# Attention scores of the next tile issued behind its value projection instead of ahead of the attention products

### What does this kernel compute?

```python
def xattn(src, tgt, mask, ...):          # src: ctx (32,128,512), tgt: layernorm(x) (32,128,256)
    k, v = split((src @ W_src.T + b_src) * mask)     # 8 heads of 32
    q = (tgt @ W_tgt.T + b_tgt) * mask
    scores = q @ k.T / sqrt(32)                      # masked keys: -inf
    upd = softmax(scores) @ v
    return concat([tgt, upd]) @ W_out.T + b_out

def ffn(x):                                          # 256 -> 1024 -> 1024 -> 1024 -> 256
    h = silu(x @ w1.T * s1) * (x @ w2.T * s2)
    h = gelu(h @ h1.T * t1)
    h = gelu(h @ h2.T * t2)
    return h @ w3.T * s3

x = x + xattn(ctx, layernorm(x), mask, ...)
out = x + ffn(layernorm(x))
```

### What does the change do?

`scores(n)` moves out of `middle_part`, where it stood at step 8 ahead of `attend(a)`, to the end of `gates_part`, behind `project_v(n)`. `middle_part` no longer takes n. The other engines' programs are the same.

```diff
                     project_k(n, 1)
                     project_q(n)
                     project_v(n)
-
-            def middle_part(f, a, n, general):
+                    scores(n)
+
+            def middle_part(f, a, general):
 
                 ends = isinstance(f, int) and f >= TILES - 2
                 for q in range(4, 12):
-                    if q == 8 and n is not None:
-                        scores(n)
                     if q == 8 and a is not None:
                         attend(a)
                         out_proj(a)
...
             def tiles(general):
-                middle_part(0, 1, 2, general)
+                middle_part(0, 1, general)
                 with pe.Fori(1, TILES - 2) as i:
                     gates_part(i, i + 1, i + 2, general)
-                    middle_part(i, i + 1, i + 2, general)
+                    middle_part(i, i + 1, general)
```

More of the change, by code:

```diff
@@ L793, in tiles @@
             def tiles(general):
-                middle_part(0, 1, 2, general)
+                middle_part(0, 1, general)
                 with pe.Fori(1, TILES - 2) as i:
                     gates_part(i, i + 1, i + 2, general)
-                    middle_part(i, i + 1, i + 2, general)
+                    middle_part(i, i + 1, general)
                 gates_part(TILES - 2, TILES - 1, None, general)
-                middle_part(TILES - 2, TILES - 1, None, general)
+                middle_part(TILES - 2, TILES - 1, general)
                 gates_part(TILES - 1, None, None, general)
-                middle_part(TILES - 1, None, None, general)
+                middle_part(TILES - 1, None, general)
             pe.wait_ge(cleared, 1)
```

### Where does the old version spend its time?

The page is one execution under the profiler, slowest core; times in us unless marked ns, Lnnn a source line. Parts: engine busy times, 40 slices in busy tenths (PEclk is TensorE's granted clock), DMA queues, the critical chain, the costliest instruction groups (busy, mean ns, idle before and its releaser), DMA issues.

```text
span 911.1 us, 20846 instructions
## 1 busy us (share of the span) xinstructions
PE 900.8 (99%) x7600; PEld 863.6 (95%) x7600; DVE 618.2 (68%) x1224; ACT 390.0 (43%) x1098; POOL 78.3 (9%) x102
## 2 busy tenths in 40 slices
PE   8899999999999999999999999999999999999998
PEld 7789999999999999999999999999999999999998
DVE  6886758668585775857768576675866858576453
ACT  6682523525344352532526235252353534455231
POOL 3635001010000100001000010100001000000000
PEclk9999999999999999999999999999999999999999
DMA  9922142311324123142321424114241132303000
GB/s 351 377 76 83 36 122 70 121 38 59 93 69 121 50 77 86 46 121 59 101 62 38 121 69 119 37 35 121 69 121 46 61 84 69 92 23 105 24 13 14
DMA packets 82348, 79.20 MB, mean 87 GB/s; under 512 B 8592, under 2 KB 74896, under 8 KB 82320
## 3 DMA queue, kind: packets, MB, share of 16 engines
q1 hardware_dynamic: 81744, 78.31, 27.5%
q10 hardware_dynamic: 576, 0.52, 0.2%
HBM read 51.55 MB, written 27.26 MB: 87 GB/s over the span
## 4 chain that ended last, share of the span: by engine, by line
PE 94%; DVE 3%; issue 1%; DMA 0%; POOL 0%; ACT 0%; SPq 0%; DVEq 0%; ACTq 0%
PE F L627 57%; PE G L627 7%; PE F L738 7%; PE G L620 6%; PE G L514 5%; PE G L478 5%; PE G L496 2%; PE S L531 2%; PE G L603 2%; DMA cT<-ctx_t 0%; PE S L467 0%; DVE g L1236 0%; DVE mx L1114 0%; DVE pr L1107 0%; DVE pr L1082 0%
## 5 line engine op out<-in xcount | busy, mean ns | idle before, releaser
L854 ACT ACTIVATE g<-F,firsts 128x256 f32<-128x256 f32 x250 | 104.9, 472 | 314.2 <-PE F L627 314.0
L627 PE MATMUL F<-hBh,H 128*128 128x256 f32 x1008 | 239.2, 282 | 0.1
L627 PE MATMUL F<-hBl,H 128*128 128x256 f32 x1008 | 236.1, 279 | 0.0
L627 PE MATMUL F<-hAh,H 128*128 128x256 f32 x992 | 235.8, 282 | 0.1
L627 PE MATMUL F<-hAl,H 128*128 128x256 f32 x992 | 232.9, 279 | 0.0
L627 PEld LDWEIGHTS F<-hBl,H 128*128 128x128 f32 x1008 | 190.0, 188 | 0.4
L627 PEld LDWEIGHTS F<-hBh,H 128*128 128x128 f32 x1008 | 189.0, 187 | 0.6 <-ACT g L854 0.3
L627 PEld LDWEIGHTS F<-hAl,H 128*128 128x128 f32 x992 | 186.9, 188 | 0.3
L627 PEld LDWEIGHTS F<-hAh,H 128*128 128x128 f32 x992 | 186.0, 187 | 1.2 <-issue 0.4
L1255 DVE CAST hBh<-g 128x512 fp32r<-128x512 f32 x64 | 27.6, 432 | 120.3 <-ACT g L854 120.3
L882 ACT ACTIVATE pr<-pr,nmx 128x128 f32<-128x128 f32 x240 | 92.7, 388 | 0.2
(11 more groups left out here) (161 smaller groups left out, 1507.1 us busy)
## 6 DMA issues: line engine op xcount, KB each, us to landing
p_dram<-pb SPq DMA_DIRECT2D x30, 512.0 KB, 3.3
pr<-p_dram SPq DMA_DIRECT2D x120, 128.0 KB, 3.2
H_raw<-h SPq DMA_DIRECT2D x16, 512.0 KB, 13.7
cT<-ctx_t SPq DMA_DIRECT2D x14, 512.0 KB, 3.3
x_dram<-xt SPq DMA_DIRECT2D x28, 256.0 KB, 2.3
out<-y SPq DMA_DIRECT2D x32, 128.0 KB, 1.7
x_in<-x_t SPq DMA_DIRECT2D x15, 256.0 KB, 2.6
x2T<-x_dram SPq DMA_DIRECT2D x60, 64.0 KB, 1.9
```

What stands on the lines that cost most here:

```text
L627: return mm(bank, W[0][:, k, cols], part[:, k, :], start=first, stop=last)
L854: fn(g[:, q % 2, m, :], mid_bank(f, q)[:, m, :], ACT.Gelu, scale=scols[:, col:col + 1]).then_inc(gelu_ready, 1)
```

### How long did it take before?

| what | value |
|---|---|
| time, median of 3 | 912.57 us (912.52 to 912.86) |
| the profiled execution | 912.86 us, its span 911.1 us |
| TensorE busy (PE) | 900.8 us, 99% |
| VectorE busy (DVE) | 618.2 us, 68% |
| ScalarE busy (ACT) | 390.0 us, 43% |
| GpSimd busy (POOL) | 78.3 us, 9% |
| granted TensorE clock | 1.0 |
| chain that ended last | PE 94%, DVE 3%, issue 1% |
| score products in that chain | PE S L531 2% |

### What was expected?

TensorE, busy 99% of the span, was taken to bound the kernel, with no new wait. Borders of 14 x 0.1 = 1.4 us, taken as 1.2 us as some is hidden, on 912.57 us gave 913.8 us, range 912.2 to 915.6 us.

### Faster or slower?

Change in run time: +0.51%.

The changed kernel took 917.59 us (median of 5, 917.21 to 917.94) against 912.86 us (912.52 to 914.38) for the kernel before on the same chip: 4.7 us more, a ratio of 1.0051 with a 95% interval of 1.0041 to 1.0062. Its profiled execution took 916.03 us, less than any of the five.

What follows compares the result with a forecast made beforehand.

Steps and rivals of the forecast that it cites:

- the new border: From the moved scores to a full FFN weight load: estimated 0.1 us net a tile, 1.4 us in 14 tiles.
- this change gains or loses no wait: Masked queries ready 2.5 us early in the new place; attention and output products still cover the last GELU in the old.
- the border from value projection to FFN: Ahead of the second FFN product: nothing lost, as that product starts at 446.90 us, where the value projection ends.
- The 0.2 us: Border from small products to a full FFN weight load, sized by attention to output projection: 0.2 us each, 3.0 us in 15.
- The way to clearly slower: Each tile pays 0.2 us at the scores-to-FFN border and 0.2 us after attention: 5.6 us, 918.2 us; slower had chance 0.28.
- less cover behind the first hidden layer: The step after the attention has 1.10 us less cover with the scores gone, costing another 0.2 us a tile.

### Why was the prediction wrong?

It forecast no measurable change, 913.8 us in a range of 912.2 to 915.6. The kernel took 917.59 us against 912.86 before. The step that failed is the price of the new border, put at 0.1 us a tile where the runs show 0.20, and a second term, the pitch of the hidden layers, was not in the sum. From the 912.57 us that the prediction started from, the doubled border alone gives 915.4 us, still inside the range; the rest of the loss carried the time beyond it.

- **TensorE bounds the kernel, and this change gains or loses no wait: right.** TensorE stays 99% busy, the masked queries are there 2.5 us ahead of the scores, and attention to output projection takes 1.01 us in both kernels. With the scores put between the attention products and the output projection, which takes them away from under the last GELU as the change does, the kernel took 913.24 us (ratio 1.0004, 0.9995 to 1.0013). In one small point it was off: it saw no wait to win, yet in that place the output projection lost its wait for ScalarE, 0.06 us a tile.
- **"Each tile pays 0.1 us net for a new border": half of what it is.** The prediction set 0.2 us for the border from scores to FFN and took half of it off, as what the border from scores to attention had cost. The main cause of the measured loss is that TensorE now changes the shape in which it uses its array (full, 32 rows, 32 columns) 4 times a tile instead of 3, at 0.20 us a change, 2.8 us in 14 tiles. With the hidden layers at the same pitch (the time from one product's start to the next) a tile takes 55.78 us instead of 55.57. Two kernels bear it out. With the scores cut in two blocks, one behind the value projection and one in the middle of the first hidden layer, there are 6 changes: a tile took 56.18 us when its slow pitch is taken off, and the kernel 925.78 us. With the scores between the halves of the value projection, again 4 changes, a tile took 55.78 us by the same measure, and the kernel 917.90 us. In the terms of the prediction, it counted one new border where there are two: it left out the step from the value projection into the scores (0.30 us from the last instruction of the value projection to the first of the scores, where those of the value projection start 0.22 us apart), having found only that the border from value projection to FFN is free. The one border that fell away, from scores to attention, was a change of shape like the others, and no cheaper part of one block: the scores take 1.10 us whether attention, output projection or FFN follows them, 0.20 us of it once per block. The Trainium skill, "TensorEngine Tiling (Array Packing)", Key Properties, names a drain at each change of tiling mode; the runs show a cost that goes with the number of changes, one between two small shapes counted too.
- **The 0.2 us was the right size by luck.** It was read from the idle time of the weight loads ahead of the output projection (3.0 us in 15). That idle time overlaps the products and is no price: with the scores put between attention and output projection it shrank to 0.2 us in 1, yet the first four instructions of the output projection held 0.97 us as before (465.20 to 466.17, and 463.91 to 464.88 before). The price has to be taken from the start times of the products.
- **A term was missing: the pitch of the hidden layers.** FFN products run at 116.7 or at 117.8 ns each for a whole stretch of 128, 0.14 us apart, with a granted clock of 1.00 in both. Of 32 such stretches 3 were slow in the one trace of the kernel before, and 7 and 18 in the two traces of the changed kernel (spans of 914.2 and 916.5 us against 911.1). In the second, pitch accounts for about 2.7 of the 5.4 us. In the timed executions 4.7 - 2.8 = 1.9 us are left for it; that it is the pitch there too is argued and not shown, as only profiled executions have a trace.
- **The way to clearly slower that was named, 918.2 us, ended near the time, for one right reason of two, and so by luck.** The full 0.2 us at the new border came; the other 0.2 us, for less cover behind the first hidden layer, did not, and what came near its size was, as far as the traces tell, the slow pitch.

What decides the pitch stays open. Two executions of the same changed kernel had 7 and 18 slow stretches, so the place of the scores does not fix it by itself. With one more score product in each of 14 tiles, one trace of the changed kernel had 3 slow stretches, and one of the kernel before had 8 instead of 3. Beside a spread of 11 between two executions of one kernel that shows no effect of the added product. Whether the pitch goes by start times, and what it is in step with, was not shown.

### What carries over to other kernels?

In a kernel bound by TensorE, count how often its stream changes between full-array, row-tiled and column-tiled products, and price each change, also one between two small shapes (0.20 us on average here); keep the small products adjacent, and move them only where a change falls away. A difference of a few tenths of a per cent in such a kernel should be checked for a change in the products' pitch in more than one trace before it is put down to the edit.

### What did the runs show of the hardware that was not expected?

- Score products of 32 rows, two instructions each, cost 28 ns an instruction in a block, plus 0.20 us a block: 16 take 0.65 us, 32 take 1.10 us, whether attention, output projection or FFN comes next.
- One more product on the same 32 rows as the one before it cost 0.22 us for its two instructions, four times the 0.056 us of a product that moves to other rows.
- The weight and product pairs of the FFN have two steady rhythms, 116.7 and 117.8 ns, kept for 128 products. They change between executions of one kernel (7 and 18 slow of 32), at a granted clock of 1.00. A slow second hidden layer came with slow gate stages behind it in nearly all cases (1.88 instead of 1.87 us for 16 products), while the last FFN layer between them took 3.78 us in either.
